# Token routing of a mixture of experts: one-hot rows on ScalarE, base look-up on TensorE, gate weights loaded in the stage before

**Trace summary.** One profiled execution on the slowest core, in us unless ns is written; L12 is line 12 of the kernel. 1 busy time (PEld: TensorE's weight loads), 2 busy tenths in 40 slices (PEclk: granted clock), 3 DMA queues, 4 the chain that ended last, 5 costly groups with the idle time before them and its releaser, 6 DMA issues.

```text
span 1101.5 us, 18653 instructions
## 1 busy us (share of the span) xinstructions
PE 1011.8 (92%) x5447; PEld 654.4 (59%) x5448; DVE 431.8 (39%) x1188; ACT 342.5 (31%) x650; POOL 298.2 (27%) x395
## 2 busy tenths in 40 slices
PE   8789999999998866169999999999999999999995
PEld 6556667666664434036666666666666666666662
DVE  5577777777677428941111111111111111111110
ACT  2255455554554524012222222222222222222221
POOL 3011101101020001113333343433334334343442
PEclk9899999999999888559999999999999999999998
DMA  6153323243230127014675776767566676667433
GB/s 214 39 151 92 88 70 87 78 111 79 64 102 21 40 106 288 10 31 132 172 206 139 229 196 170 213 154 223 144 161 201 157 220 195 182 146 220 79 62 56
DMA packets 51756, 146.69 MB, mean 133 GB/s; under 512 B 9856, under 2 KB 19200, under 8 KB 47360
## 3 DMA queue, kind: packets, MB, share of 16 engines
q1 hardware_dynamic: 32016, 103.11, 28.4%
q0 software_dynamic: 17632, 42.74, 19.9%
q10 hardware_dynamic: 2064, 0.26, 0.2%
HBM read 100.73 MB, written 29.36 MB: 118 GB/s over the span
## 4 chain that ended last, share of the span: by engine, by line
PE 55%; issue 0%; DMA 0%; POOL 0%; ACT 0%; DVE 0%; POOLq 0%; ACTq 0%
PE y_ps L1547 18%; PE g_ps L1530 16%; PE u_ps L1530 15%; PE xt_ps L1523 3%; PE at_ps L1539 2%; DMA xg<-xd,gidx 0%; POOL out_x L1434 0%; ACT yb L1466 0%; ACT xT L1455 0%; DVE aT L1488 0%; ACT sg L1459 0%; DVE a L1501 0%; DVE a L1502 0%; POOL gidx L1417 0%; ACTq L1465 0%
## 5 line engine op out<-in xcount | busy, mean ns | idle before, releaser
L1547 PE MATMUL y_ps<-W,aT 128*128 x468 | 215.7, 597 | 0.8 <-DVE aT L1488 0.8
L1434 POOL DMA_INDIRECT out_x<-yb,yidx x78 | 125.3, 1606 | 299.4 <-DMA out_x<-yb,yidx 135.9
L394 ACT ACTIVATE pt<-stp 128x512 f32<-128x512 f32 x256 | 139.2, 597 | 152.9 <-PE stp L720 152.3
L1530 PE MATMUL g_ps<-W,xT 128*128 x624 | 183.3, 437 | 0.9 <-ACT xT L1455 0.9
L1530 PE MATMUL u_ps<-W,xT 128*128 x624 | 180.8, 432 | 0.0
L515 DVE TENSOR_REDUCE mx<-s 128x2 f32<-128x512 f32 x256 | 163.1, 681 | 37.7 <-PE s L706 37.0
L1530 PEld LDWEIGHTS u_ps<-W,xT 128*128 128x128 f32 x624 | 118.8, 190 | 49.6 <-issue 0.4
L1501 DVE TENSOR_TENSOR a<-u_ps,sg 128x192 f32<-128x192 f32 x78 | 27.9, 357 | 290.9 <-ACT sg L1459 290.9
L1530 PEld LDWEIGHTS g_ps<-W,xT 128*128 128x128 f32 x624 | 113.5, 192 | 39.0 <-issue 2.4
L1547 PEld LDWEIGHTS y_ps<-W,aT 128*128 128x128 f32 x468 | 83.5, 192 | 77.0 <-issue 77.0
L1459 ACT ACTIVATE sg<-g_ps 128x320 f32<-128x320 f32 x78 | 34.1, 437 | 305.7 <-PE u_ps L1530 305.7
(11 more groups left out here) (186 smaller groups left out, 902.3 us busy)
## 6 DMA issues: line engine op xcount, KB each, us to landing
W<-in_wts SPq DMA_DIRECT2D x32, 2048.0 KB, 8.1
qst<-q SPq DMA_DIRECT2D x42, 256.0 KB, 5.0
xs<-in_x SPq DMA_DIRECT2D x8, 512.0 KB, 3.7
ctxT<-in_ctx SPq DMA_DIRECT2D x8, 512.0 KB, 4.0
out_x<-xs SPq DMA_DIRECT2D x16, 256.0 KB, 2.2
kst<-k SPq DMA_DIRECT2D x48, 64.0 KB, 2.1
xd<-xs SPq DMA_DIRECT2D x11, 256.0 KB, 2.3
qst<-nm SPq DMA_DIRECT2D x128, 2.0 KB
```

Of the source, the lines that this page charges most:

```text
L394: act.activation(pt[g % 2][:, 2 * (j % 2) + r, :, :], stp[n % STP][:, :, :], ACT.Exp, scale=DH ** -0.5).then_inc(exp_done, 1)
L1434: pool.indirect_dma_start(out[:, :], bass.IndirectOffsetOnAxis(yidx[p][:, :], 0), yb[p][:, :], None, compute_op=ALU.add).then_inc(y_added, ...
L1530: m = pe.matmul(ps_[p][:, 0:IW], xT[p][:, c, :], W[:, bass.ds(buf, 1), (2 * c + g) * IW:(2 * c + g + 1) * IW] .rearrange("p a f -> p (a f) ...
L1547: m = pe.matmul(y_ps[:, :], aT[p][:, c, :], W[:, bass.ds(buf, 1), GW + c * D:GW + (c + 1) * D].rearrange("p a d -> p (a d)"), start=(c == ...
```

**Old kernel.**

- median of 3 runs: 1101.87 us (1097.48 to 1102.64)
- the profiled execution: 1103.29 us, its span 1101.5 us
- PE busy: 1011.8 us (92%)
- DVE busy: 431.8 us (39%)
- ACT busy: 342.5 us (31%)
- stretch 60 to 300 us (attention): PE busy: 54.88, 59.61, 59.38 and 59.45 of each 60 us
- stretch 406 to 470 us (routing): DVE, PE, ACT busy: 51.64, 26.79, 14.75 of 64 us
- stretch 470 to 1101 us (rest of the routing, experts): PE busy: 609.36 of 631 us

**Computes.**

```python
x = x + _L0_xattn_ref(_layernorm(x), ctx, ctx, Wq, Wk, Wv, Wfc, bfc)     # 8 x 256 tokens of 512
x = x + _L0_ffn_ref(_layernorm(x), gate_w, Wg, Wu, Wd, cWg, cWu, cWd)
# inside _L0_ffn_ref, T = 2048 tokens
logits = x2d @ gate_w.T                        # T x 32
rw = softmax(logits); scores = sigmoid(logits)
_, sel = top_k(scores, 4)
w = take_along_axis(rw, sel); w = w / w.sum(-1, keepdims=True)
cw_large[rows, sel] += w; cw_small[rows, sel // 2] += w
large = einsum('eti,eih->th', silu(x Wg[e]) * (x Wu[e]) * cw_large, Wd)  # small: likewise with cW*, 16 experts
return large + 0.05 * small
```

**Patch.**

- The gate weights `gw` are loaded by the attention, in its last batch but one, and no longer at the start of the routing; TensorE waits for them behind the first four turns of tiles.
- `rown` is made by ScalarE: `away = |iota - r|`, then `relu(number - number * away)` over four choices at once. VectorE only makes `-r`.
- The base of an expert (its first slot) is no longer read on VectorE by a product with `oh` and a sum. TensorE turns `oh` (four turns a group), ScalarE copies the turned one-hots to bfloat16, and 16 matmuls with `bsel`, which holds the bases, give the base of each choice.
- VectorE makes `ohq` by one instruction for the four choices of a tile, where there were four.
- VectorE multiplies `oh` with the places of a group in one instruction, where there were four.
- In the attention the product with the values stands ahead of the scores for the maxima at every even pair; before, at pairs 0, 6, 10 and 14.

```diff
-VALUES_FIRST = (0, 6, 10, 14)
+VALUES_FIRST = tuple(range(0, J, 2))
...
                         load_x(b + 4)
+                    if j == 2 * CH and b == NB - 2:
+                        sp.dma_start(gw[:, :, :], gate_w).then_inc(gw_loaded, DMA)
                     if j == CH and b >= 2:
...
         def _(sp):
-            sp.dma_start(gw[:, :, :], gate_w).then_inc(gw_loaded, DMA)
             load_expert(sp, wts, W, w_loaded, 0, 0)
...
+            def oh_evac(g):
+                act.wait_ge(ohT_full, g + 1)
+                act.copy(ohT[:, of(g), :], xt_ps[g % 2][:, :].rearrange("p (t n) -> p t n", t=GT)).then_inc(ohT_ready, 1)
+
             def exponentials(g):
...
                 act.activation(e4[:, of(g), :], d4[:, of(g), :], ACT.Exp).then_inc(e4_ready, 1)
+
+            def rows(g):
+
+                act.wait_ge(rf_ready, g + 1)
+                for t in range(g * GT, (g + 1) * GT):
+                    for k in range(K_):
+                        m = act.activation(away[t % 2][:, k, :], iota_r[:, :], ACT.Abs, bias=rf[:, t, k:k + 1])
+                    m.then_inc(away_ready, 1)
+                    act.wait_ge(away_ready, t + 1)
+                    act.activation(rown[:, t, :, :], away[t % 2][:, :, :], ACT.Relu, bias=number[:, t:t + 1],
+                                   scale=minus[:, t:t + 1]).then_inc(rown_ready, 1)
...
                 if g < NG - 2:
                     x_evac((g + 2) * GT)
                     x_evac((g + 2) * GT + 1)
-                exponentials(g)
+                    exponentials(g)
             parts_evac(NG - 1)
             lg_evac(NG - 1)
+            exponentials(NG - 2)
+            act.wait_ge(minus_ready, 1)
+            act.wait_ge(iotas, 2)
+            oh_evac(0)
+            rows(0)
+            oh_evac(1)
+            oh_evac(2)
             exponentials(NG - 1)
+            rows(1)
+            oh_evac(NG - 1)
+            rows(2)
             act.wait_ge(w_ready, NG)
             act.dma_start(xd[:, D:D + E_].rearrange("(t p) e -> p t e", p=P), wrow[:, :, :]).then_inc(w_stored, DMA)
+            rows(NG - 1)
         @block.tensor
         def _(pe):
...
                 m.then_inc(lg_full, 1)
+
+            def turn_oh(g):
+
+                if g == 0:
+                    pe.wait_ge(xt_empty, NT)
+                pe.wait_ge(oh_ready, g + 1)
+                if g >= 2:
+                    pe.wait_ge(ohT_ready, g - 1)
+                for t in range(GT):
+                    m = pe.transpose(xt_ps[g % 2][:, t * P:(t + 1) * P],
+                                     oh[:, g * GT + t, :, :].rearrange("p k e -> p (k e)"), ident[:, :])
+                m.then_inc(ohT_full, 1)
...
-            pe.wait_ge(gw_loaded, DMA)
             for t in range(GT):
                 transpose(t)
+            pe.wait_ge(gw_loaded, DMA)
             pe.wait_ge(id4_ready, 1)
...
             partial_logits(NG - 1)
             sum_logits(NG - 1)
+            turn_oh(0)
+            turn_oh(1)
             places(NG - 2)
             places(NG - 1)
+            turn_oh(NG - 2)
+            turn_oh(NG - 1)
             pe.wait_ge(ends_ready, 1)
             pe.matmul(cnt_ps[:, E_:E_ + NS], ones[0:E_, :], past[:, :], start=True, stop=True).then_inc(ends_full, 1)
+            pe.wait_ge(ohT_ready, NG)
+            pe.wait_ge(bsel_ready, 1)
             for t in range(NT):
+                m = pe.matmul(lg_ps[:, t, 0:K_], ohT[:, t, :], bsel[:, :], start=True, stop=True)
+            m.then_inc(base_full, 1)
+
+            for t in range(NT):
+                pe.wait_ge(rown_ready, t + 1)
                 pe.wait_ge(ohq_ready, t + 1)
                 for k in range(K_):
...
                 done(dve.tensor_copy(idf[:, of(g), :], idx[:, of(g), 0:K_]))
-                done(dve.tensor_tensor(oh[:, of(g), :, :].rearrange("p t k e -> p (t k) e"),
+                (dve.tensor_tensor(oh[:, of(g), :, :].rearrange("p t k e -> p (t k) e"),
                                        iota_e[:, :].unsqueeze(1).broadcast_to([P, GT * K_, E_]),
                                        idf[:, of(g), :].rearrange("p t k -> p (t k)").unsqueeze(2)
-                                       .broadcast_to([P, GT * K_, E_]), ALU.is_equal))
+                                       .broadcast_to([P, GT * K_, E_]), ALU.is_equal).then_inc(oh_ready, 1))
+                dve.wait_ge(oh_ready, g + 1)
                 dve.tensor_tensor(m1[:, :, :], oh[:, of(g), 0, :], oh[:, of(g), 1, :], ALU.add)
...
                 dve.wait_ge(pos_full, g + 1)
-                for t in range(g * GT, (g + 1) * GT):
-                    s = dve.tensor_tensor(pr[:, t, :, :], oh[:, t, :, :],
-                                          pos_of(g)[:, t - g * GT:t - g * GT + 1, :].broadcast_to([P, K_, E_]), ALU.mult)
-                done(s)
-                done(dve.tensor_reduce(placef[:, of(g), :], pr[:, of(g), :, :], AX.X, ALU.add))
+                done(dve.tensor_tensor(pr[:, :, :, :], oh[:, of(g), :, :],
+                                       pos_of(g).unsqueeze(2).broadcast_to([P, GT, K_, E_]), ALU.mult))
+                done(dve.tensor_reduce(placef[:, of(g), :], pr[:, :, :, :], AX.X, ALU.add))
                 done(dve.tensor_copy(place[:, of(g), :], placef[:, of(g), :]))
                 done(dve.tensor_scalar(ri[:, of(g), :], place[:, of(g), :], P - 1, None, ALU.bitwise_and))
-                done(dve.tensor_copy(rf[:, of(g), :], ri[:, of(g), :]))
-                for t in range(g * GT, (g + 1) * GT):
-                    for k in range(K_):
-                        dve.tensor_scalar(rown[:, t, k, :], iota_r[:, :], rf[:, t, k:k + 1], number[:, t:t + 1],
-                                          ALU.is_equal, ALU.mult)
+                dve.tensor_scalar(rf[:, of(g), :], ri[:, of(g), :], -1.0, None, ALU.mult).then_inc(rf_ready, 1)
...
             dve.wait_ge(iotas, 2)
+            dve.tensor_scalar(minus[:, :], number[:, :], -1.0, None, ALU.mult).then_inc(minus_ready, 1)
             largest(0)
...
             done(dve.tensor_tensor_scan(cum[:, :], sl[:, :], zero[:, :], 0.0, ALU.add, ALU.add))
-            dve.tensor_tensor(base[:, :], cum[:, :], sl[:, :], ALU.subtract)
+            done(dve.tensor_tensor(base[:, :], cum[:, :], sl[:, :], ALU.subtract))
+            done(dve.tensor_tensor(basex[:, :], base[:, :], ident4[:, :], ALU.mult))
+            done(dve.tensor_reduce(basep[:, :], basex[:, :], AX.X, ALU.add))
+            dve.tensor_scalar(bsel[:, :], kmask[:, :], basep[:, :], None, ALU.mult).then_inc(bsel_ready, 1)
             done(dve.tensor_tensor(end_x[:, :], cum[0:E_, :], ident[0:E_, 0:E_], ALU.mult))
...
-            for k in range(K_):
-                s = dve.tensor_tensor(pr[:, :, k, :], oh[:, :, k, :], base[:, :].unsqueeze(1).broadcast_to([P, NT, E_]),
-                                      ALU.mult)
-            dve.tensor_scalar(ji[:, :, :], place[:, :, :], 7, None, ALU.arith_shift_right)
-            done(s)
-            done(dve.tensor_reduce(bf[:, :, :], pr[:, :, :, :], AX.X, ALU.add))
+            done(dve.tensor_scalar(ji[:, :, :], place[:, :, :], 7, None, ALU.arith_shift_right))
             done(dve.tensor_copy(jf[:, :, :], ji[:, :, :]))
-            done(dve.tensor_tensor(qf[:, :, :], bf[:, :, :], jf[:, :, :], ALU.add))
-            for t in range(NT):
-                for k in range(K_):
-                    s = dve.tensor_scalar(ohq[:, t, k, :], iota_q[:, :], qf[:, t, k:k + 1], None, ALU.is_equal)
-                s.then_inc(ohq_ready, 1)
-
             done(dve.tensor_copy(cum_i[:, :], cum[:, :]))
...
             dve.tensor_scalar(slot_buf[:, 0:NS], slot_e[:, 0:NS], NW - 1, None, ALU.bitwise_and)
+
+            dve.wait_ge(base_full, 1)
+            done(dve.tensor_tensor(qf[:, :, :], lg_ps[:, :, 0:K_], jf[:, :, :], ALU.add))
+            for t in range(NT):
+                dve.tensor_tensor(ohq[:, t, :, :], iota_q[:, :].unsqueeze(1).broadcast_to([P, K_, NS]),
+                                  qf[:, t, :].unsqueeze(2).broadcast_to([P, K_, NS]), ALU.is_equal).then_inc(ohq_ready, 1)
```

More of the change, by code:

```diff
@@ L42, with attention @@
 VW = 2 * DH
-def attention(nc, x_in, ctx_in, wq, wk, wv, wfc, bfc, xs, ident, new, out, xd, kept, xd_stored):
+def attention(nc, x_in, ctx_in, wq, wk, wv, wfc, bfc, xs, ident, new, out, xd, kept, xd_stored, gw, gate_w,
+              gw_loaded):
     with ExitStack() as ctx:
@@ L976, in load_expert, with route @@
     sp.dma_start(W[:, p, :], wts[bass.ds(e, 1)].rearrange("e p n -> (e p) n")).then_inc(loaded[p], DMA)
-def route(nc, gate_w, xs, ident, new, xd, out, tabs, wts, W, w_loaded, kept, xd_stored):
+def route(nc, gw, gw_loaded, xs, ident, new, xd, out, tabs, wts, W, w_loaded, kept, xd_stored):
     tok, dst, slot_e, slot_buf, cum_i, turns = tabs
@@ L990, in route @@
         st, mv, rstd = new
-        gw = sb("gw", [P, C, E_], F32)
         eps = sb("r_eps", [P, 1], F32)
@@ L1012, in route @@
         none = sb("none", [P, 1], F32)
-        number = sb("number", [P, NT], F32)
```

(20 more changed lines are left out.)

**Effect.** Faster: a run takes 1.5% less time than it did.

| | before | after |
|---|---|---|
| median | 1099.67 us (4 runs, 1096.29 to 1102.64) | 1082.03 us (4 runs, 1080.47 to 1085.47) |
| ratio to before | | 0.9845, 95% interval 0.9803 to 0.9887 |
| profiled execution: span | 1101.5 us | 1080.0 us |
| start of the routing (first instruction of its block) | 406.15 | 399.80 |
| first copy of logits | 418.22 | 409.24 |

The kernel became 17.6 us faster by the medians. In the profiled pair 21.5 us are gone: 6.35 before the routing begins, 12.89 in the routing (72.80 to 59.91) and 2.26 in the experts' stage, which runs the same instructions.

What follows compares the result with a forecast made beforehand. VectorE bounded the routing before; ScalarE was to be the new limit. From 1101.87 us, 17.5 in the routing (3.5 for gate weights included) and 2 in the attention gave 1082.4, rounded to 1083 us, range 1076 to 1091.

Steps and rivals of the forecast that it cites:

- the attention's order: In the attention, values ahead of the scores give VectorE time for the maxima: perhaps 2 us of 8.0 us waited.
- That step: In the routing, VectorE loses row one-hots (3.67 us in each of four groups) and base look-up (5.3 us).
- ScalarE's price for a tile of rows: In the routing, four `Abs` and one `Relu` take about 1.5 us with their wait, 25 us in all.
- The rival of the forecast: ScalarE's rows cost 2.7 us more a tile, giving about 1125 us; slower by over 0.5% had chance 0.02.
- A wait that was forecast: In the routing, ScalarE stands for the last group until about 439 us.
- ScalarE would be the new limit: At the routing's end, ScalarE's last row comes near 458.5 us, shortly after VectorE's last `ohq` near 457.
- VectorE's side: In the routing, `ohq` as 16 instructions of 384 elements takes 8 to 9 us instead of 9.96.
- ScalarE could begin with the rows: In the routing, ScalarE's rows can't begin before the last logits are copied, near 430 us.
- The gate weights: At the routing's start, earlier loading removes TensorE's 5.51 us wait; 3.5 us counted after ScalarE's table load.
- the experts' stage only shifts: The experts' stage, after the routing, only shifts; no gain of its own was counted.

**Why the prediction held in total, and where a step of it missed.**

The forecast was 1083 us (1076 to 1091), as a sum of 17.5 us in the routing and 2 us in the attention; the measured median is 1082.03 us, 17.6 us under the kernel before. The total came out in part by luck, because two terms missed in opposite directions: the routing gave 12.89 us in the profiled pair, and the attention's order about 5 us by the medians.

**The main cause: the routing fell from 72.80 to 59.91 us** because VectorE, which was busy for 59.78 of the 72.80 us, lost the row one-hots and the base look-up. That step held: 10.26 of the 12.89 us that went lie behind the first logits, where VectorE was the limit, and with the rows put back on VectorE alone the routing took 63.61 us. The parts are not a sum of separate gains, though. Counted from the first logits to the first gather index, the stretch was 60.73 us before. With the base look-up on TensorE and the wider instructions, and the rows still on VectorE, it is 55.19 us; with the rows moved to ScalarE too, 50.47 us; with the rows on ScalarE and the look-up back on VectorE, 48.27 us. So either move frees VectorE, and the move of the rows to ScalarE, with the wider instructions, does more than both moves together: the look-up's copies of turned one-hots take 2.2 us of the engine that has become the limit. What the wider instructions gave by themselves was not run.

**The missed term: ScalarE's price for a tile of rows.** The forecast took 1.5 us for four `Abs` and one `Relu`, from copies of 128 and 512 columns (0.27 us, and 1.07 us for two). These copies add up to 1.62 us, so the sum was low by itself; measured is 2.02 us a tile. Instructions by form in the changed routing (line, engine, operation, shapes, count, busy us, mean ns, idle before):

```profile
L1145 ACT ACTIVATE away<-iota_r,rf 128x128 f16<-128x128 f16 x64 | 20.2, 387 | 0.0
L1148 ACT ACTIVATE rown<-away,number,minus 128x512 f16<-128x512 f16 x16 | 13.0, 813 | 0.5
```

An `Abs` of 128 columns takes 387 ns where a copy of as many took 266 ns, and a `Relu` of 512 takes 813 ns where the copy takes 586. What the copies lack are the operands that give one value per partition: `Abs` has one (the bias), `Relu` two (bias and scale). The copies also read PSUM, the memory that TensorE writes, where these read SBUF, the working memory. Two rows of the experts' stage in the kernel before tell the two apart, a copy with such an operand (the scale `wt`) and one without, both from PSUM and of one size:

```profile
L1466 ACT ACTIVATE yb<-y_ps,wt 128x512 f32<-128x512 f32 x78 | 53.7, 688 | 167.1 <-PE y_ps L1547 162.9
L1455 ACT COPY xT<-xt_ps 128x512 f32<-128x512 f32 x79 | 46.3, 586 | 40.9 <-PE xt_ps L1523 40.9
```

One operand makes 102 ns there, so most of the 121 and 227 ns by which `Abs` and `Relu` exceed the copies are the operands, and the price stood in the profile that the forecast was made from. The Trainium skill, "ScalarE: Activation LUTs", section "What ACT_TABLE_LOAD costs", says that each such operand adds about 93 ns, and gives 280 ns + 0.833 ns a column for an instruction with one and 186 ns + 0.833 ns a column for one with none. By that page an estimate for `Abs` is 387 ns and for `Relu` with two operands 799 ns; the trace agrees, with 387 and 813 ns. The rival of the forecast, 2.7 us more a tile by table loads and waits between instructions, did not come: it was 0.5 us more, and the routing holds one table load, at its start.

Four tiles fewer on ScalarE moved the end by 6.40 us when the last group was given to VectorE, which took the kernel to 1076.24 us. So the routing gained 12.89 us where 17.5 were forecast.

**A wait that was forecast did not come.** The forecast let ScalarE stand, behind the first group of rows, for the last group until 32.85 us into the routing. It never stood: the first group took 8.07 us instead of 6.2, and the second began 32.82 us into the routing, at the moment forecast, but by chance. From there three groups and a copy took 24.74 us where 19.5 were forecast, and these 5.2 us make the routing's miss of 4.6; 0.6 us came back, as the gather index followed ScalarE's last row by 2.35 us and the last `ohq` of the kernel before by 2.97.

**That ScalarE would be the new limit held, by a wider margin than forecast.** Its last row was forecast 1.5 us behind VectorE's last `ohq`; it stood 7.6 us behind it (457.36 and 449.77 us). VectorE's side was priced well: 16 instructions of 384 columns took 7.59 us, 8 to 9 were forecast, and they replaced 64 that took 9.96 us. That ScalarE could begin with the rows only about 24 us into the routing held too: it began 23.69 us into it.

**The gate weights: forecast 3.5 us, 2.6 us in the profiled pair.** The time from the routing's start to the first logits fell from 12.07 to 9.44 us. TensorE's turns began 3.66 us earlier in the stage, close to the forecast, but the first eight matmuls of the logits took 1.94 us instead of 1.06: the granted clock stood at 0.50 for 6.7 us in both kernels, and only in the changed one did these matmuls fall into that stretch. In a profile with the early load in which the clock stayed at 1.00 the time to the first logits was 7.30 us. With the late load put back alone the kernel took 1083.27 us, within the spread of the changed one.

**The attention's order: forecast about 2 us, measured about 5.** With the order undone alone the kernel took 1087.47 us, with the order alone changed 1095.32 us against 1100.19. The mechanism, that the values put first give VectorE time for its maxima, was right in part. From the tenth output tile to the thirteenth, at clock 1.00 in both, the stretch fell from 61.10 to 58.90 us; TensorE's waits for maxima fell from 4.0 to 2.9 us in it, and the rest was another wait, 1.3 us for ScalarE's copies of the products with the values, that went too. From the first output to the tenth the order changed nothing (198.1 to 198.7 us in all eight profiles). That these 2.2 us are about what was forecast for the whole attention is partly luck. Over the tenth tile to the last, the two profiles of the old order took 91.23 and 91.49 us, the six of the new one 85.18 to 87.66 us, and beyond the 2.2 us the difference goes with the granted clock in the records. Whether the order has a part in that clock stays open.

**That the experts' stage only shifts** held within its spread: it took 622.55 us before, and 620.29 to 623.19 us in the seven kernels after it.

**What to carry to other kernels.**

Before work is moved to an idle engine, price it there by an instruction with the same kinds of operands (here a copy with a scale per partition stood in the profile, at 688 ns where a plain one took 586), and lay the engine's whole list beside the one that is relieved: the fastest split tried here was neither all on VectorE nor all on ScalarE, but three groups of four on ScalarE. When two moves relieve the same engine, try each alone; the second can be a loss if it puts side work, here 2.2 us of copies, on the engine that the first one filled. The Trainium skill, "ScalarE: Activation LUTs", section "Rules for kernel authors", advises VectorE for `relu` and such simple work; the trace agrees, with 3.67 us of VectorE against 8.07 us of ScalarE (423.49 to 431.56) for a group's rows, and the move still paid, since ScalarE stood idle.

**What the runs showed of the hardware beyond what was expected.**

- On ScalarE one operand with a value per partition made a copy of 512 columns from PSUM 102 ns longer (688 and 586 ns). An instruction of 5 columns from SBUF took 302 to 312 ns with one (`Ln` with a bias) and 207 to 208 ns without (`Exp`), in the routing of both kernels.
- An early start of TensorE does not bring its whole length. Behind the sparse end of the attention the clock fell to 0.50 for 6.7 us, 2.3 us into the routing in the kernel before, where TensorE stood idle, and 1.4 us into it in the changed one, where eight turns had just run in 1.06 us. The eight matmuls behind the turns took 1.06 us when they came after that stretch and 1.94 us in it. Of five profiles with the early load one kept 1.00 up to the first logits, which came 7.30 us into the stage; in the four others the mean clock up to there was 0.64 to 0.80, and they came at 8.19 to 9.44 us.
- On VectorE one comparison of 384 columns with both inputs broadcast comes every 474 ns (7.59 us for 16), where four of 96 columns with one value per partition come every 623 ns (9.96 us for 64).
